# First attention of a three-attention block: the order of the transposes, of the output product and of ScalarE's splits

## What was changed

On TensorE the transposes of a pair were in the order unit 2p head A, unit 2p head B, unit 2p + 1 head A, unit 2p + 1 head B, then the outer projections, then the output product of the pair before. Now both heads A are turned first, then B of unit 2p, then comes the output product of the pair before, then B of unit 2p + 1, then the outer projections. The first pair has no output product. `turns(u, x)` gives the count of `t0_done` that stands for unit u and head x in the new order, and the three waits on it use it. On ScalarE the splits of a pair's late (or last) weight piece now precede both copies of the turned B; before, they stood between the two. No instruction is added or taken away.

```diff
--- before.py
+++ after.py
@@ -366,6 +366,10 @@
 
             return (SB, TB)[s % 2][x]
 
+        def turns(u, x):
+
+            return 4 * (u // 2) + 2 * x + u % 2 + 1
+
         def turned(u):
             return head_bank(u)[:, 0:B * P]
 
@@ -577,7 +581,7 @@
                                    scale=SCALE).then_inc(q_ready, 1)
 
             def pt_b(u):
-                act.wait_ge(t0_done, 2 * u + 2)
+                act.wait_ge(t0_done, turns(u, 1))
                 wait(act, av0_done, u - 1)
                 act.activation(flat(probsT[1][u % 2][:]), pair_bank(u, 1)[:], ACT.Copy).then_inc(ptB_ready, 1)
 
@@ -619,7 +623,7 @@
                     act.wait_ge(max0_done, 2 * s + x + 1)
                     if p >= 1:
 
-                        act.wait_ge(t0_done, 2 * (s - 2) + x + 1)
+                        act.wait_ge(t0_done, turns(s - 2, x))
                     for it in range(2):
                         ins = act.activation(probs[x][b][:, it, :], pair_bank(s, x)[:, L * it:L * it + L], ACT.Exp,
                                              bias=nmax[x][:, b, it:it + 1], accum_out=sums[x][:, b, it:it + 1])
@@ -642,9 +646,9 @@
                 if p:
                     av_high(p - 1)
                 evac(inner[1])
-                pt_b(2 * p)
                 for piece in late if p else last:
                     split(piece)
+                pt_b(2 * p)
                 pt_b(2 * p + 1)
                 for job in outer:
                     evac(job)
@@ -794,7 +798,7 @@
                 dve.tensor_tensor(av_lo[:], AVB[:], av_hi[:].bitcast(F32), ALU.subtract).then_inc(av0_lo_ready, 1)
 
             def pt_a(u):
-                dve.wait_ge(t0_done, 2 * u + 1)
+                dve.wait_ge(t0_done, turns(u, 0))
                 wait(dve, av0_done, u - 1)
                 dve.tensor_copy(flat(probsT[0][u % 2][:]), pair_bank(u, 0)[:]).then_inc(ptA_ready, 1)
 
@@ -1101,13 +1105,12 @@
                             if it == 1 and q is q0_hi and k is k0_hi:
                                 ins.then_inc(s0_done, 1)
 
-            def transposes0(u):
-                for x in range(2):
-                    pe.wait_ge((normA_done, normB_done)[x], u + 1)
-                    for jt in range(2):
-                        for it in range(2):
-                            ins = pe.transpose(pair_bank(u, x)[:, L * jt + P * it:L * jt + P * it + P], probs[x][u % 2][:, it, P * jt:P * jt + P], ident)
-                    ins.then_inc(t0_done, 1)
+            def transposes0(u, x):
+                pe.wait_ge((normA_done, normB_done)[x], u + 1)
+                for jt in range(2):
+                    for it in range(2):
+                        ins = pe.transpose(pair_bank(u, x)[:, L * jt + P * it:L * jt + P * it + P], probs[x][u % 2][:, it, P * jt:P * jt + P], ident)
+                ins.then_inc(t0_done, 1)
 
             def weighted0(u):
                 p, b = divmod(u, 2)
@@ -1217,12 +1220,14 @@
                     pe.wait_ge(c_lo_ready, 1)
                 for job in inner:
                     project(job)
-                transposes0(2 * p)
-                transposes0(2 * p + 1)
+                transposes0(2 * p, 0)
+                transposes0(2 * p + 1, 0)
+                transposes0(2 * p, 1)
+                if p:
+                    out_product0(p - 1)
+                transposes0(2 * p + 1, 1)
                 for job in outer:
                     project(job)
-                if p:
-                    out_product0(p - 1)
 
 
             fill = iter(BRIDGE)
```

## What the kernel has to compute

```python
def first(z, u, Wqkv0, Wqkv1, Winj0, Winj1, Wo, bo, r_w_bias):   # z, u: (16, 128, 256)
    chunks = []
    for i, (s, e) in enumerate(((0, 128), (128, 256))):
        h = einsum('od,bdl->bol', Wqkv[i], z[:, :, s:e]) + einsum('od,bdl->bol', Winj[i], u[:, :, s:e])
        chunks.append(h)
    q, k, v = split(concatenate(chunks, axis=2), 3, axis=1)      # each 16 heads x 64 rows x 256
    score = einsum('bndi,bndj->bnij', q + r_w_bias[None, :, :, None], k) * 64 ** -0.5
    prob = softmax(score, axis=-1)
    attn = einsum('bnij,bndj->bndi', prob, v)                    # reshaped to (b, 1024, 256)
    x = einsum('od,bdl->bol', Wo, attn) + bo[None, :, None] + z
    return (x - mean(x, axis=1)) * rsqrt(var(x, axis=1) + 1e-05)

def reference(x, ctx, ...):
    x = first(x, ctx, ...)
    for i in (1, 2):      # two cross attentions on ctx, 16 heads of 128, one more key and value (the biases)
        x = x + cross_attention(layer_norm(x), ctx, ...)
    return x + gelu(layer_norm(x) @ w_fc1 + b_fc1) @ w_fc2 + b_fc2
```

## Baseline

| | us |
|---|---|
| median of 3 runs | 248.17 (248.12 to 249.04) |
| the profiled execution, its time | 247.61 |
| its span on the slowest core | 245.5 |
| TensorE busy in the span | 240.6 (98%) |
| ScalarE busy | 187.3 (76%) |
| VectorE busy | 173.8 (71%) |
| GpSimd busy | 97.6 (40%) |
| TensorE's share of the chain that ended last | 91% |

### Profiler output for the unedited kernel

The page is one execution under the profiler, slowest core; times in us unless marked ns, Lnnn a source line. Parts: engine busy times, 40 slices in busy tenths (PEclk is TensorE's granted clock), DMA queues, the critical chain, the costliest instruction groups (busy, mean ns, idle before and its releaser), DMA issues.

```text
span 245.5 us, 5659 instructions; the slowest of 8 cores (244.1 to 245.5 us)
## 1 busy us (share of the span) xinstructions
PE 240.6 (98%) x1966; PEld 221.3 (90%) x1966; DVE 173.8 (71%) x376; ACT 187.3 (76%) x489; POOL 97.6 (40%) x106
## 2 busy tenths in 40 slices
PE   8998999999999999999999999999999999999995
PEld 8977887878878879789999999999999999999995
DVE  1268989497879987559566767966956799965641
ACT  3379988786979996647986888966798899965580
POOL 0003764452326645322863345542336466731000
PEclk9999999999999999999999999999999999999999
DMA  6983562336613416534693743563365367200001
GB/s 143 290 233 135 142 162 77 99 102 91 154 41 88 108 65 172 148 112 119 155 252 107 180 129 91 157 190 100 106 183 171 88 194 233 43 6 1 3 0 43
DMA packets 10075, 30.17 MB, mean 123 GB/s; under 512 B 1120, under 2 KB 2880, under 8 KB 10048
## 3 DMA queue, kind: packets, MB, share of 16 engines
q1 hardware_dynamic: 9616, 28.25, 41.4%
q10 hardware_dynamic: 432, 1.57, 3.0%
HBM read 29.54 MB, written 0.28 MB: 121 GB/s over the span
## 4 chain that ended last, share of the span: by engine, by line
PE 91%; DVE 3%; ACT 3%; issue 1%; POOL 1%; POOLq 0%; ACTq 0%
PE bank L163 17%; PE bank L165 16%; PE bank L164 16%; PE bank L1264 6%; PE bank L1169 6%; PE bank L1109 5%; PE bank L1124 5%; PE bank L1099 5%; PE bank L1148 4%; PE bank L1160 3%; PE bank L1018 3%; ACT L532 1%; DVE short_lo L764 1%; PE bank L1315 1%; PE bank L1141 1%
## 5 line engine op out<-in xcount | busy, mean ns | idle before, releaser
L463 POOL TENSOR_TENSOR short_lo<-raw,short_hi 128x576 fp32r<-128x576 f32 (+1 forms) x27 | 36.1, 1335 | 39.3 <-ACT short_hi L542 36.1
L500 POOL TENSOR_TENSOR pB<-pB,rsumB 128x512 f32<-128x512 f32 x16 | 18.5, 1154 | 41.9 <-DVE pA L886 21.3
L542 ACT ACTIVATE short_hi<-raw 128x1024 fp32r<-128x1024 f32 x30 | 31.7, 1057 | 1.7 <-DMA raw<-in_w 1.7
L486 POOL TENSOR_TENSOR v_sb<-v_sb,c_rsum 128x256 f32<-128x256 f32 x32 | 19.6, 612 | 32.6 <-DVE c_rsum L858 32.6
L702 ACT ACTIVATE v_sb<-bank,c_nmax 128x129 f32<-128x129 f32 x64 | 23.0, 365 | 9.2 <-DVE c_nmax L967 8.7
L764 DVE TENSOR_TENSOR short_lo<-raw,short_hi 128x448 fp32r<-128x448 f32 (+2 forms) x30 | 26.0, 868 | 3.0 <-ACT short_hi L542 3.0
L463 POOL TENSOR_TENSOR long_lo<-raw,long_hi 128x384 fp32r<-128x384 f32 (+1 forms) x17 | 19.8, 1163 | 10.2 <-ACT long_hi L542 10.0
L163 PE MATMUL bank<-q0h,long_hi 128*128 128x256 f32 x64 | 20.6, 322 | 0.0
L964 DVE COPY v_sb<-bank 128x256 f32<-128x256 f32 x32 | 13.6, 425 | 9.6 <-PE bank L1160 9.0
L1264 PE MATMUL bank<-k_sb,v_sb 128*128 128x129 f32 x128 | 19.9, 277 | 0.2
L1169 PE MATMUL bank<-v_sb 128*128 128x128 f32 x128 | 19.4, 273 | 0.0
(11 more groups left out here) (191 smaller groups left out, 861.1 us busy)
## 6 DMA issues: line engine op xcount, KB each, us to landing
raw<-in_w SPq DMA_DIRECT2D x47, 512.0 KB, 4.6
v_sb<-in_w_halves SPq DMA_DIRECT2D x4, 256.0 KB, 6.4
v_sb<-shift_dram ACTq DMA_DIRECT2D x2, 512.0 KB, 6.3
u_raw<-in_out_biases SPq DMA_DIRECT2D x6, 128.0 KB, 9.1
shift<-shift_dram SPq DMA_DIRECT2D x1, 512.0 KB, 6.5
shift<-shift_dram ACTq DMA_DIRECT2D x1, 512.0 KB, 6.4
X<-in_x SPq DMA_DIRECT2D x1, 256.0 KB, 2.9
u_raw<-in_u SPq DMA_DIRECT2D x1, 256.0 KB, 5.7
```

The costliest lines, as they stand in the source:

```text
L463: pool.tensor_tensor(lo[:, cut], raw_of(piece)[:, cut], hi[:, cut].bitcast(F32), ALU.subtract).then_inc(split_lo_pool, 1)
L486: pool.tensor_tensor(cp[i][:, :, 0:P], cp[i][:, :, 0:P], factor, ALU.mult).then_inc(norm_done, 1)
L500: pool.tensor_tensor(probs[1][b][:], probs[1][b][:], factor, ALU.mult).then_inc(normB_done, 1)
L542: act.activation(hi[:, cut], raw_of(piece)[:, cut], ACT.Copy).then_inc(split_hi_act, 1)
```

## Expected

TensorE was taken to set the time in the first attention; 0.2 us won back on waits and 0.7 us lost to extra steps gave +0.5 us, so 248.6 us, range 247.5 to 249.6.

## On the chip

About level: a run takes 0.47% more time than it did.

The changed kernel takes 249.0 us (median of 20 runs; before 248.18 us, 20 runs), 0.8 us more by the medians. The ratio is 1.0047, with a 95% interval of 1.0036 to 1.0059, which is about 1.2 us slower and just inside half a per cent. Ratios are taken over fast runs alone, those in which every core had the full clock; the last two experiments had one such run between them, since several cores were granted 0.886 of it, so for them the cores at full clock are compared.

A forecast was written before the change was run, and what follows sets the result against it.

The forecast's parts named there:

- the sum: Whole kernel: 0.2 us won back on waits against 0.7 us for extra steps, so +0.5 us.
- At most 1 us could come back: TensorE before the transposes: 2.2 us of waits for GpSimd's head B, about 1.2 of it in the first pair.
- av_lo is no sooner there than the scaled head B: TensorE waits 0.1 to 0.2 us for av_lo instead of scaled probabilities; about 0.2 us won back over seven pairs.
- One more step from transposes to a product: TensorE, once more per pair: a slower start behind transposes costs about 0.1 us, 0.7 us over seven pairs.
- ScalarE's new order gives nothing: ScalarE's split before its copies ends up to 0.7 us sooner, but nothing on TensorE waited for it there.
- The copies of head B still land before the next scores: ScalarE's copies, now behind the split, were still to land before the next scores; no cost counted.
- the strongest way to slower: Pairs 0, 5, 6: the 1.05 us split delays head B's copy, scores wait 0.3 us each; about 249.8 us.

The follow-up runs named there:

- the last two experiments: Kernel before, output product moved ahead of the outer projections: 245.8 us; changed kernel, product put back behind them in pairs 1, 3, 4: 245.7 us; kernel before 245.2.

## Afterwards

### Why the sum came near and its steps did not

The measured outcome, 1.2 us or 0.47% slower, has one place: pairs 1 to 6 of the first attention, whose stretch went from 62.13 to 63.44 us. **The main cause is that the output product, moved ahead of the outer projections, makes VectorE's low part of the next keys (k0l) late.** VectorE then works on it when it should take the maxima of the next pair, and the chain from scores to maxima, exponentials, scaling and av_lo, the low part that the product reads, ends 0.33 us later. With that move alone, made in the kernel before with the transposes as they were, the stretch grew by 0.73 us, all of it in pairs 2, 4 and 5, the ones whose forerunner ends with a projection of keys. The second cause is the wait for av_lo that the product meets between the transposes: with the product there only in pairs 2, 5, 6 and 7, ahead of which no k0l is late, pairs 2 and 5 were still 0.12 and 0.11 us longer than before. The parts add up: 0.73 for the late k0l; 0.11 in each of the pairs 1 to 5 for the wait for av_lo, 0.55 (measured in pairs 2 and 5, taken to be the same in the others); 0.11 in pair 6; less 0.10 that the order A, A, B, B takes off pair 1; 1.29 of the measured 1.31 us.

Two limits of this account. That it is k0l through which the moved product acts is read from the traces; no run took the lateness of k0l away and left all else, and the one that moved VectorE's k0l behind the first maxima put it between those of the two units and was slower still (250.41 us, 1.0107 of before). And a late k0l costs only where something waits at the end of the chain: with av_hi and av_lo made one job sooner the maxima were as late as in the changed kernel, 1.34 us behind the scores, and the stretch took 61.63 us, 0.50 less than before.

Point by point:

- *At most 1 us could come back, since only the waits for GpSimd's head B can be closed.* Not contradicted: the most that came back in any run was 0.50 us of the stretch, with av_lo made sooner. With the product put back behind the projections and the rest of the change kept, the kernel took 247.66 us, 1.0002 of before: the other parts of the change are worth nothing by themselves.
- *av_lo is no sooner there than the scaled head B, so the wait changes its name and keeps its size; 0.2 us won back.* The new name was right: in pairs 1 to 5 of the changed kernel the product waits for VectorE's av_lo. The size was wrong, and so was the sign of this term: the waits did not keep their size but about doubled. Outside pair 0 there had been 1.0 us of waits until GpSimd's head B; now there are 2.0 us until av_lo and 0.4 us until scaled head A. I had put the new waits at 0.1 to 0.2 us each; counted from head B's group to the product they were 0.40 in pairs 2 and 5 and 1.8 us in all. With av_hi and av_lo made one job sooner the waits for av_lo went and the kernel took 247.07 us, 0.9979 of before (247.65 us beside it).
- *One more step from transposes to a product costs 0.1 us a pair, 0.7 in all.* This step failed; it is worth nothing. The lines of the kernel before could have said so. TensorE in pair 4, where nothing waits:

```profile
65.73 0.60 PE L1109 MATMUL bank<-small,pA 128*128 128x128 f32 x4
66.17 0.60 PE L1109 MATMUL bank<-small,pB 128*128 128x128 f32 x4
66.53 0.36 PE L163 MATMUL bank<-z_lo,short_hi 128*128 128x256 f32 x1
66.73 0.28 PE L164 MATMUL bank<-z_hi,short_lo 128*128 128x256 f32 x1
```

  The first product behind the transposes does hold the next back to 0.20 us instead of 0.11 (66.53, 66.73). But the last group of transposes gives it back: groups start 0.44 us apart (65.73, 66.17), and the product comes 0.36 us after the last group's start (66.53). I had read only the second half. With av_lo sooner, pair 4 took 10.39 us with the extra step and 10.42 before without it.
- *ScalarE's new order gives nothing.* Right: alone it measured 1.0005 (0.999 to 1.0019).
- *Nothing was said of the outer projections.* That was the gap. The product was costed where it went in, and not where it pushed others back: the projections behind it end 0.7 us later, and k0l with them. Together with the late chain, head A's second group, moved 0.44 us ahead, found its operand missing by 0.2 us in pairs 2 and 5; that wait was not in the sum either.
- *The copies of head B still land before the next scores; or else, the strongest way to slower, ScalarE's split holds the copy back in pairs without outer projections and the scores wait 0.3 us each.* A copy did land late, but not by the split. The last copy of pair 5, against the second unit's scores of pair 6:

```profile
79.48 0.60 ACT L586 ACTIVATE pTB<-bank 128x512 f32<-128x512 f32 x1 [0.94 <-PE bank L1112]
...
80.07 0.28 PE L1103 MATMUL bank<-k0h,q0h 64*128 64x256 f32 x2
...
80.19 0.21 PEld L1103 LDWEIGHTS bank<-k0l,q0h 64*128 64x128 f32 x2
```

  ScalarE stood idle for 0.94 us ahead of this copy, until the transposes that it copies were done, and these now stand behind the output product. The copy ends at 80.08, the load of the second unit's scores follows 0.11 us later, and pair 6 is 0.11 us longer than before. With the product ahead of the outer projections but behind all transposes pair 6 took 9.14 us, and with ScalarE's new order alone 9.13, as before (9.13); with the product between the transposes it took 9.21 to 9.24. So the cost comes with the product's place; that it goes by way of this copy is read from the trace only.

So the time came out at 249.0 where 248.6 was forecast, and in the right direction, but with a term of 0.7 us that does not exist in the place of a cause of 0.7 us that I did not see. That the sum came near is luck; against the 0.5 us forecast, the 1.2 us measured are more than double, by the waits that grew where I had them shrink.

The Trainium skill, page "Trainium Architecture — The Big Picture", section "Inside one NeuronCore", says that each engine has its own instruction stream and meets the others at semaphores only; its page "PSUM — Partial Sum Buffer", section "Engine vs sequencer instructions", adds that ScalarE, VectorE and GpSimd work their queues strictly in order. By that rule a job that becomes ready late stops all that stand behind it in its engine's list, even those whose operands are there. The trace agrees: in pair 2 VectorE could have begun the maximum 1.01 us behind the scores, as it did before, and began it at 1.35 us, right behind k0l.

### What to carry to other kernels

When a piece of work is moved to fill a wait, follow also what it is moved ahead of: list the consumers of the work that now comes later, and look at what stands behind them in their engine's order. To fill a wait with work that hangs on the same chain of operands renames the wait, and here made it longer; first make its operand sooner (one swap in the lists of ScalarE and of VectorE turned a loss of 0.5% into a gain of 0.2%), then move it. And where many stages repeat, compare the lengths of the stages between equal events; they agreed within 0.02 us between cores and showed differences of 0.1 us that no time of the whole kernel could.

### What was not expected of the hardware

A step from transposes to a matmul of another kind cost next to nothing in sum here: the step into it is 0.08 us shorter (0.36 for 0.44) and the next is 0.09 us longer (0.20 for 0.11). And a wait at the head of a group cost slightly more than its idle time: the three matmuls of the output product took 0.80 us from their start to the next group where they had waited (44.31 to 45.11) and 0.78 us where they had not (43.72 to 44.50). No run shows why.
